# One bank moved from the turning and projecting of an attention pipeline to the scores of its second pass

### What does this kernel compute?

```python
q = (x @ wq.T).reshape(B, T, H, D).transpose(0, 2, 1, 3)
k = (x @ wk.T).reshape(B, T, H, D).transpose(0, 2, 1, 3)
v = (x @ wv.T).reshape(B, T, H, D).transpose(0, 2, 1, 3)
q, k, v = (_l2norm(q), _l2norm(k), _l2norm(v))
scores = jnp.einsum('bhqd,bhkd->bhqk', q, k) * tau[0]
scores = jnp.where(causal, scores, -jnp.inf)
p = jax.nn.softmax(scores, axis=-1)
out = jnp.einsum('bhqk,bhkd->bhqd', p, v)
return out * nu[0]
```

### What was edited?

The second pass gets four banks, and the turning and projecting gets one. The order of the steps stays as it was on every engine. The waits follow the number of banks: a pair of scores in the second pass waits for the exponential four places before its second score instead of three, and every use of the one TB bank waits for the last reader of the use right before it. The uses of TB are: turns of x (xt), projections (qkv), turns of q and of k (sttq, sttk), turns of the sums (out) and of the maxima (nm).

```diff
-                SB, XB, PV, TB = banks[0:3], banks[3:5], banks[5], banks[6:8]
+                SB, XB, PV, TB = banks[0:4], banks[4:6], banks[6], banks[7:8]
...
-                    t_bank["xt", 0, b] = uses % 2
+                    t_bank["xt", 0, b] = uses % len(TB)
                     uses += 1
...
-                                    t_bank[name + part, half(g, off), i] = uses % 2
+                                    t_bank[name + part, half(g, off), i] = uses % len(TB)
                                     uses += 1
...
-                        free = [None, None]
+                        free = [None] * len(TB)
...
-                                if seq[1] >= 3:
-                                    pe.wait_ge(c_p, seq[1] - 2)
+                                if seq[1] >= len(SB):
+                                    pe.wait_ge(c_p, seq[1] - len(SB) + 1)
...
-                                        pe.matmul(SB[seq[k] % 3][:, c:c + w], kT[u % 3][rows_of(h), h // 2, j * P:(j + 1) * P],
+                                        pe.matmul(SB[seq[k] % len(SB)][:, c:c + w], kT[u % 3][rows_of(h), h // 2, j * P:(j + 1) * P],
                                                   qT[u % 3][rows_of(h), h // 2, j * P:], start=True, stop=False)
...
-                                    act.activation(pb[v % 2 * HG + 2 * pair_ + k][:, 0:w], SB[n % 3][:, 0:w], ACT.Exp).then_inc(c_p, 1)
+                                    act.activation(pb[v % 2 * HG + 2 * pair_ + k][:, 0:w], SB[n % len(SB)][:, 0:w], ACT.Exp).then_inc(c_p, 1)
```

More of the change, by code:

```diff
@@ L577, in attention @@
                         if seq_after(g, G_XT + kk) is not None:
-                            t_bank["xt", seq_after(g, G_XT + kk), kk] = uses % 2
+                            t_bank["xt", seq_after(g, G_XT + kk), kk] = uses % len(TB)
                             uses += 1
@@ L677, in _ @@
                                         h = grp * HG + 2 * pair_ + k
-                                        pe.matmul(SB[seq[k] % 3][:, c:c + w], kT[u % 3][rows_of(h), h // 2, j * P:(j + 1) * P],
+                                        pe.matmul(SB[seq[k] % len(SB)][:, c:c + w], kT[u % 3][rows_of(h), h // 2, j * P:(j + 1) * P],
                                                   qT[u % 3][rows_of(h), h // 2, j * P:], start=True, stop=False)
                                     for k in range(2):
-                                        last = pe.matmul(SB[seq[k] % 3][:, c:c + P], identb[:, :], maskTb[:, :], start=False, stop=True)
+                                        last = pe.matmul(SB[seq[k] % len(SB)][:, c:c + P], identb[:, :], maskTb[:, :], start=False, stop=True)
                                         if j == js[-1]:
```

### What did one profiled run look like?

The page is one execution under the profiler, slowest core; times in us unless marked ns, Lnnn a source line. Parts: engine busy times, 40 slices in busy tenths (PEclk is TensorE's granted clock), DMA queues, the critical chain, the costliest instruction groups (busy, mean ns, idle before and its releaser), DMA issues. The chain is left out here.

```text
span 1083.4 us, 13896 instructions
## 1 busy us (share of the span) xinstructions
PE 706.3 (65%) x4478; PEld 526.0 (49%) x4478; DVE 543.1 (50%) x1104; ACT 386.4 (36%) x739; POOL 304.7 (28%) x527
## 2 busy tenths in 40 slices
PE   0543933837599960047889988998877584999800
PEld 0443733726577750045545554554327464777700
DVE  1766574384233423436767666765306661433323
ACT  1560732312244430022456555555431131444400
POOL 1412113537100017533334414332001073000065
PEclk9976965557699985566899999999865585999955
DMA  8202002165333323200000000000006423333234
GB/s 287 96 1 68 29 0 64 50 185 178 98 111 105 117 69 103 72 1 0 2 2 2 2 1 2 1 2 2 2 1 141 86 102 112 98 105 111 79 119 134
DMA packets 49277, 74.11 MB, mean 68 GB/s; under 512 B 5033, under 2 KB 43225, under 8 KB 48857
## 3 DMA queue, kind: packets, MB, share of 16 engines
q1 hardware_dynamic: 43065, 56.43, 17.6%
q0 software_dynamic: 6144, 16.79, 4.8%
HBM read 37.58 MB, written 35.49 MB: 67 GB/s over the span
## 5 line engine op out<-in xcount | busy, mean ns | idle before, releaser
L1154 POOL DMA_INDIRECT work_m<-yslot,slot_m x64 | 60.9, 951 | 274.1 <-DMA yslot<-work_m 255.2
L934 DVE TENSOR_REDUCE nmx<-bank 128x1 f32<-128x512 f32 (+3 forms) x176 | 104.8, 637 | 48.9 <-PE bank L657 39.7
L778 ACT ACTIVATE pball<-bank 128x384 f32<-128x384 f32 (+1 forms) x192 | 90.6, 524 | 96.7 <-PE bank L681 96.7
L1413 DVE TENSOR_TENSOR xTl_m<-bank,xTh_m 128x512 fp32r<-128x512 f32 x48 | 33.2, 691 | 106.8 <-ACT xTh_m L1232 106.8
L1145 POOL DMA_INDIRECT xslot<-xnm_m,slot_m x64 | 64.1, 1002 | 74.7 <-DVE slot_m L1357 55.8
L1562 PE MATMUL bank<-w2h_m,xTh_m 88*128 x192 | 63.6, 331 | 10.4 <-issue 7.7
L1539 PE MATMUL bank<-w1h,xTh_m 128*128 x192 | 60.4, 315 | 13.5 <-issue 10.4
L1431 DVE SCALAR_TENSOR_TENSOR x_all<-work_m,wtop_m,x_all 128x256 f32<-128x256 f32 x64 | 31.0, 485 | 67.4 <-DMA work_m<-yslot,slot_m 66.3
L651 PE MATMUL bank<-kT,qT 64*128 64x128 f32 (+3 forms) x256 | 50.8, 425 | 16.0 <-DVE nmx L934 15.5
L678 PE MATMUL bank<-qT,kT 64*128 64x128 f32 (+3 forms) x256 | 56.0, 435 | 6.2 <-ACT pball L778 3.5
L1252 ACT ACTIVATE work_m<-bank 128x512 f32<-128x512 f32 x48 | 28.7, 598 | 73.8 <-PE bank L1564 73.8
(11 more groups left out here) (247 smaller groups left out, 1964.7 us busy)
## 6 DMA issues: line engine op xcount, KB each, us to landing
work_m<-xslot SPq DMA_DIRECT2D x48, 256.0 KB, 2.9
yslot<-work_m SPq DMA_DIRECT2D x48, 256.0 KB, 2.1
xslot<-zero SPq DMA_DIRECT2D x1, 6144.0 KB, 20.2
st<-w SPq DMA_DIRECT2D x8, 374.0 KB, 5.3
w2hd<-w2h_m SPq DMA_DIRECT2D x1, 2992.0 KB
w2ld<-w2l_m SPq DMA_DIRECT2D x1, 2992.0 KB
w2h_m<-w2hd SPq DMA_DIRECT2D x1, 2992.0 KB
w2l_m<-w2ld SPq DMA_DIRECT2D x1, 2992.0 KB
```

Of the source, the lines that this page charges most:

```text
L778: act.activation(pb[v % 2 * HG + 2 * pair_ + k][:, 0:w], SB[n % 3][:, 0:w], ACT.Exp).then_inc(c_p, 1)
L934: dve.tensor_reduce(nmx[u % 2][:, h % 2, h // 2:h // 2 + nh, qt], XB[k % 2][:, 0:nh * (qt + 1) * P].rearrange("p (h w) -> p h w", h=nh), A ...
L1154: pool.indirect_dma_start(out=gy[t % NGAT][k], out_offset=None, in_=yslot, in_offset=bass.IndirectOffsetOnAxis(ap=slot[k][:, t:t + 1], axi ...
```

### How fast was the old version?

| what | value |
|---|---|
| time, median of 3 | 1083.98 us (1081.26 to 1092.63) |
| profiled execution | 1085.14 us, span 1083.4 us, mean granted clock 0.795 |
| TensorE matmul, busy over the span | 706.3 us (65%) |
| VectorE, busy over the span | 543.1 us (50%) |
| ScalarE, busy over the span | 386.4 us (36%) |
| copy of a q turn (L800), mean from 480 to 720 us | 599 ns |
| copy of a k turn (L982), the same stretch | 691 ns |
| square and copy of a projected tile (L789, L793), the same | 492 and 485 ns |

### What was expected?

TensorE was taken to bound the kernel where the change acts; 37 us of stalls over seven halves, plus 2 for the fill and 3 for clock gaps, less 3 from the score bank, gave 1123 us, range 1106 to 1141.

### Did it help?

Slower: a run takes 6.2% more time than it did.

The changed kernel took 1157.62 us (median of 4 runs, 1148.7 to 1169.21), the kernel before 1086.45 us (median of 4); the ratio is 1.0625, with a 95% interval from 1.0518 to 1.0732: it is slower by 5 to 7%. The ratio leaves out the one run of 1169.21 us, which is over 1.5% above the fastest of its kernel, so it is a little under the quotient of the two medians. The profiled executions took 1161.83 us (span 1160.1 us) and 1085.14 us (span 1083.4 us).

A forecast was written before the change was run, and what follows sets the result against it.

The forecast's parts named there:

- TensorE bounds the pipeline, and delays of it lengthen the end: Where the change acts, TensorE is busy 36.5 of 40 us, so whatever makes it wait there lengthens the end.
- The stalls behind each copy: In each half, turns wait for the last reader of the one bank: 5.8 us, or 37 us over seven halves.
- The single delay: k turns wait for ScalarE's copy of q: about 1.15 us for each of the first two token tiles.
- The filling of the pipeline: Before the pipeline is full, the fill adds about 2 us.
- Gaps that lower TensorE's clock here and there: Gaps in TensorE's work lower its clock here and there, adding another 3 us.
- The fourth score bank gives 3 us back: In the second pass, it removes only the wait of scores for an exponential, 2.9 us in all.
- The other side: Strongest way to not slower: delays fall in TensorE's waits on VectorE or GpSimd; ends at 1081 us; within 1%: chance 0.04.

### Why was the prediction right in direction and too low in size?

The main cause: one bank for everything that is turned or projected makes TensorE stand before k turns, maxima and sums, and these short stalls, none over 1.1 us in the full pipeline, bring its clock down for much of the time, though not every time, which costs more than the stalls do. Two kernels with three score banks and one shared bank, with the same waits, show it: with TensorE standing in the waits the kernel took 1172.45 us, with matmuls that nobody reads, into an unused bank, inside the waits 1123.19 us, while the kernel before took 1081.61 us on the same chip. The granted clock of the full pipeline was 0.73 and 0.95 in these two, and 0.97 in the kernel before. The changed kernel itself shows both prices: in one execution a half of the pipeline (eight of one sequence's heads, 251 matmuls) ran at a clock of 0.99 and took 40.9 us, where the kernel before took 35.4 us at 1.00; in another execution the same half ran at 0.70 and took 50.7 us.

- **TensorE bounds the pipeline, and delays of it lengthen the end: right.** In the kernel before it was busy for 226.4 of 250.2 us of the full pipeline, and neither VectorE nor ScalarE did more work after the change (165.5 and 136.8 us busy against 164.0 and 136.4).
- **The stalls behind each copy, about 5.8 us for each half, 37 us in seven halves: right.** With the waits filled by matmuls the full pipeline took 287.1 us instead of 250.2, which is 36.9 us more and an upper bound; in the half that ran at a clock of 0.99 the stalls alone cost 5.6 us, where 5.3 us were forecast (5.8 less 0.5 that other waits hide). The single delay was right as well: k turns started 1.62 us after q turns instead of 0.45 us, 1.17 us more where 1.15 us was forecast.
- **The filling of the pipeline, 2 us: too low.** From the first turn of x to the first turn of the maxima it took 80.4 us instead of 65.9 us. Of these 14.5 us, 8.6 are longer busy time of the same matmuls (51.35 - 42.80), at a clock of 0.52 instead of 0.63.
- **"Gaps that lower TensorE's clock here and there", 3 us: the step that failed.** It was sized as an exception, and it became the rule: the clock fell from 0.97 to 0.77, and the same 1690 matmuls were busy for 281.05 us instead of 226.4 us. Between the two kernels with three score banks, waits empty and waits filled, the term measures 49 us (1172.45 - 1123.19). In the trace the loss of the full pipeline therefore shows up as busy time, 54.6 us, and only 20.5 us as idle time. An estimate from the half at 0.99 puts about 6 of the 54.6 us (0.9 us in each of seven halves) on work of TensorE that no longer overlaps, turns of q and k above all, and the rest on the clock.
- **The fourth score bank gives 3 us back: not settled.** Without it the kernel took 1170.04 us against 1161.93 us, which has the forecast sign, but the difference is within the spread of the runs.
- **The other side, stalls that hide in waits for VectorE and GpSimd: did not come about.** Those two waits shrank in the full pipeline, from 10.6 to 5.8 us and from 5.9 to 2.6 us. That is 8.1 us, more than the 3.5 us that were allowed for, but TensorE was also slower there. With the waits filled and the clock at 0.95 they shrank by 4.0 us (to 8.9 and 3.6 us), close to the 3.5 us.

Split by the kernel with filled waits, the 90.8 us that the shared bank costs are 41.6 us of delays, filling included (1123.19 - 1081.61), and 49.3 us of clock (1172.45 - 1123.19). The forecast had 39 us (37 + 2) and 3 us for these two.

The Trainium skill, page "TensorE: Matmul & The Clock Gate", section "A second HAM failure mode: psum-queue depth-cycling", tells of a kernel that cycles through PSUM banks and in which TensorE "micro-idles between MM groups frequently enough" that its clock swings between the two levels. This case's trace agrees, in that the clock swings between the two levels around short stalls: in one profile of the changed kernel TensorE had six stalls of 0.7 to 1.0 us between 613 and 635 us, and the granted clock was 0.50 from 621.5 to 646 us and 1.00 from 651 to 656 us.

### What carries over to other kernels?

Where TensorE bounds a stage and its clock is near 1.00, price a new wait twice: once by its length, and once by the matmuls behind it that would run at half the clock; here the second price, 49.3 us, was larger than the first, 41.6 us. Read the granted clock and TensorE's busy time for the same count of matmuls in both traces before looking at waits, for a loss by the clock hides as busy time. If only one use can have a bank of its own, try first the one that has to wait for a reader behind other work, as the turns of k for the copy of q behind two exponentials: with three score banks, giving only the turns of k a bank of their own brought the kernel from 1172.45 to 1099.97 us, and giving one to the sums and the maxima brought it to 1123.54 us. All uses on two banks in rotation, as in the kernel before, took 1081.61 us.

### What did the runs show of the hardware that was not expected?

- The work in the full pipeline, as busy time times granted clock, is nearly the same in all kernels without added matmuls: 226.4 x 0.97 = 220 us before, 281.05 x 0.77 = 216 us after, 291.48 x 0.73 = 213 us with three score banks and one shared bank, 250.34 x 0.87 = 218 us with three score banks and with sums and maxima in a bank of their own. So the busy time of the same matmuls can be told from the clock to within some 3%.
- Matmuls whose results nobody reads, put into the waits of the kernel with three score banks and one shared bank, made it 49.3 us faster, though they added 48.8 us of busy time in the full stretch:

```profile
L610 PE MATMUL bank<-maskb,identb 128*128 128x512 bf16 x177 | 48.8, 400 | 0.0
```

- The loss by the clock is not in proportion to the stalls. In the kernel with three score banks and one shared bank, taking away 16.7 us of waits, by a bank for the sums and the maxima, saved 48.9 us.
- The clock goes with the spread of one and the same kernel: the changed kernel took 1137.74 us with a mean clock of 0.773 over the span, and 1171.6 us with 0.739.
- TensorE can be busy without pause and stay at the low level: from 636.5 to 646 us it was busy for 9.5 of 9.5 us at a granted clock of 0.50.
- The same group of short stalls lowered the clock in one half and not in another. In one execution of the changed kernel the clock was 1.00 from 695 to 769.5 us, through seven stalls of 0.7 to 1.0 us within 20 us (710 to 730 us). What tells the two cases apart stays open.

```profile
695.00:769.50 74.50, 60.80 (x451) 33.87 (x451) 44.65 (x97) 38.99 (x88) 25.59 (x76) 1.00 0.01 1
```
